# Another table of places for the steps of the second stage of a two-part attention and expert kernel

**Trace summary.** One profiled execution on the slowest core, in us unless ns is written; L12 is line 12 of the kernel. 1 busy time (PEld: TensorE's weight loads), 2 busy tenths in 40 slices (PEclk: granted clock), 3 DMA queues, 4 the chain that ended last, 5 costly groups with the idle time before them and its releaser, 6 DMA issues.

```text
span 628.7 us, 13532 instructions
## 1 busy us (share of the span) xinstructions
PE 602.0 (96%) x4724; PEld 393.0 (63%) x4724; DVE 483.7 (77%) x1797; ACT 403.4 (64%) x690; POOL 316.5 (50%) x382
## 2 busy tenths in 40 slices
PE   7999999999999999999999999999999999999895
PEld 4586644445456666666666666666666666667785
DVE  2857867958777799977999898889888978863555
ACT  3564635555646686777677768686777666775653
POOL 8140242512343556555747474557555655565853
PEclk9999967759889999999999999999999989999999
DMA  9701003302400240034003400340132000000000
GB/s 309 241 3 35 1 3 117 87 3 102 98 7 1 103 102 2 3 120 102 4 3 119 104 1 3 130 93 2 51 115 60 3 19 3 2 3 18 0 18 18
DMA packets 25269, 34.67 MB, mean 55 GB/s; under 512 B 7849, under 2 KB 14450, under 8 KB 24946
## 3 DMA queue, kind: packets, MB, share of 16 engines
q1 hardware_dynamic: 24450, 33.80, 18.5%
q10 hardware_dynamic: 752, 0.01, 0.1%
HBM read 20.17 MB, written 13.11 MB: 53 GB/s over the span
## 4 chain that ended last, share of the span: by engine, by line
PE 73%; DVE 11%; issue 3%; ACT 2%; POOL 1%; SPq 1%; DMA 0%; DVEq 0%; POOLq 0%
PE turn L1220 17%; PE turn L1211 14%; PE psV L1276 12%; PE psS L1246 7%; PE psW L1264 7%; DVE psS L1497 4%; PE turn L1177 3%; PE turn L1156 2%; PE turn L1098 2%; PE turn L1190 1%; DVE late L1562 1%; PE turn L1203 1%; PE turn L1090 1%; PE turn L1143 1%; ACT late L1362 1%
## 5 line engine op out<-in xcount | busy, mean ns | idle before, releaser
L1497 DVE CUSTOM_DVE_ANT_0 psS<-psS,maskb 128x128 f32<-128x128 f32 (+1 forms) x498 | 232.4, 518 | 47.8 <-PE psS L1246 47.0
L1404 ACT ACTIVATE prob<-psW 128x1024 f32<-128x1024 f32 (+1 forms) x192 | 182.7, 952 | 77.6 <-PE psW L1264 77.3
L1048 POOL TENSOR_SCALAR_AFFINE_SELECT prob<-prob 128x512 f32<-128x512 f32 x128 | 80.0, 635 | 169.2 <-ACT prob L1404 168.9
L1220 PE MATMUL turn<-wexp,late 128*128 128x128 f32 x1016 | 129.5, 281 | 2.0 <-DVE late L1562 1.3
L1220 PEld LDWEIGHTS turn<-wexp,late 128*128 128x128 f32 x1016 | 119.3, 193 | 12.6 <-issue 7.4
L1246 PE MATMUL psS<-kT,qT 24*128 24x256 f32 (+1 forms) x498 | 110.7, 419 | 6.2 <-DVE top L1497 4.9
L1562 DVE SCALAR_TENSOR_TENSOR late<-late,turn 128x512 f32<-128x512 f32 x128 | 87.2, 684 | 38.2 <-ACT late L1362 35.1
L1362 ACT ACTIVATE late<-turn 128x512 f32<-128x512 f32 x128 | 76.4, 600 | 43.1 <-PE turn L1211 39.4
L1264 PE MATMUL psW<-qT,kT 26*128 26x256 f32 (+2 forms) x512 | 96.7, 412 | 3.0 <-ACT prob L1404 2.0
L1276 PE MATMUL psV<-prob,va 128*32 128x512 f32 (+3 forms) x1024 | 93.9, 463 | 0.2 <-POOL prob L1048 0.2
L1062 POOL TENSOR_TENSOR late<-late 128x512 f32<-128x512 f32 x62 | 79.1, 1276 | 4.9
(11 more groups left out here) (283 smaller groups left out, 782.6 us busy)
## 6 DMA issues: line engine op xcount, KB each, us to landing
kT<-stackk SPq DMA_DIRECT2D x28, 192.0 KB
qT<-stackq SPq DMA_DIRECT2D x28, 192.0 KB
qT<-shiftT SPq DMA_DIRECT2D x256, 2.0 KB
stackk<-ks SPq DMA_DIRECT2D x7, 512.0 KB, 3.2
stackq<-qs SPq DMA_DIRECT2D x7, 512.0 KB, 3.8
prob<-in_xT SPq DMA_DIRECT2D x4, 512.0 KB, 6.3
X<-in_x SPq DMA_DIRECT2D x1, 2048.0 KB, 15.8
out<-late SPq DMA_DIRECT2D x8, 256.0 KB, 2.4
```

The costliest lines, as they stand in the source:

```text
L1048: pool.affine_select(out=blk, in_=blk, compare_op=ALU.is_ge, fill=0.0, base=0, pattern=[[0, 4], [1, P]], channel_multiplier=-1).then_inc(s ...
L1220: last = mm(into[:, D * c:D * c + D], hid[:, n % 2, k, P * c:P * c + P], wexp2[:, n, k, :], start=(k == 0), stop=(k == 1))
L1404: A(into, src, ACT.Exp).then_inc(s["exp_ready"], 1)
L1497: last = V.tensor_tensor_reduce(at, at, maskb[:, T - P * (c + 1):T], 1.0, BIG, ALU.add, ALU.max, top[:, u % 2, c, 2 * p + j:2 * p + j + 1])
```

**Old kernel.**

- time before, median of 3 runs: 627.96 us (626.74 to 630.35)
- the profiled execution's own time: 630.59 us
- its span: 628.7 us
- mean granted TensorE clock: 0.955 of full speed
- busy: TensorE matmul: 602.0 us (96%)
- busy: VectorE: 483.7 us (77%)
- busy: ScalarE: 403.4 us (64%)
- busy: GpSimd: 316.5 us (50%)

**Reference program.**

```python
h = _rmsnorm(x, g1)                                   # 16 heads of width 8, causal
scores = jnp.einsum('bqhd,bkhd->bhqk', q, k) / jnp.sqrt(jnp.asarray(hd, h.dtype))
a = jax.nn.softmax(jnp.where(causal, scores, -1e9), axis=-1)
x = x + jnp.einsum('bhqk,bkhd->bqhd', a, v).reshape(B, S, D) @ Wo
h = _rmsnorm(x, g2)                                   # 8 experts of width 256, the best 2 weighted
hid = jax.nn.silu(jnp.einsum('td,edh->teh', t, w1))
ye = jnp.einsum('teh,ehd->ted', hid, w2)
x = x + jnp.einsum('te,ted->td', combine, ye)
x = _layernorm(x)
```

**Patch.** Only the tables of places change: those of the score, maximum, weight, select and value steps, of the expert units and what follows them, of the steps around each sequence, of the first, second and last sequence apart, and of the unread products, of which there are 56 where there were 57. No instruction's work changes; what changes is the order in which each engine issues its instructions, and with it which step uses which of the three banks. Score steps mostly stand two steps apart, and the products that take the whole array stand in 192 stretches.

```diff
 AHEAD = 10
 WEIGHT_AT = [
-    0.021, -0.023, 0.172, 0.091, 0.147, 0.116,
+    0.027, 0.021, 0.35, 0.584, -0.027, 0.138,
 ]
 
 SCORE_AT = [
-    0.235, 0.285, 0.164, 0.086, 0.012, 0.113,
+    0.327, 0.427, 0.238, 0.158, 0.006, 0.3,
 ]
 
 MAXIMUM_AT = [
-    0.19, 0.195, 0.078, 0.31, 0.048, 0.568,
+    0.196, 0.307, -0.09, 0.149, 0.033, 0.499,
 ]
 
 UNIT_AT = [
-    14.615, 14.909, 15.962, 16.872, 17.392, 17.868, 20.157, 20.546, 21.905, 22.696, 23.886, 24.349, 25.857,
-    26.285, 28.022, 28.855, 29.343, 29.779, 31.595, 32.474, 33.025, 34.234, 35.443, 37.743,
+    14.423, 14.966, 15.802, 16.913, 17.881, 18.388, 19.441, 21.34, 22.265, 22.654, 23.492, 24.05, 26.046,
+    26.933, 27.947, 29.06, 28.882, 29.977, 31.735, 32.787, 33.421, 34.725, 35.761, 37.526,
 ]
 
...
 LAST_UNIT_AT = [
-    15.102, 16.675, 17.855, 19.388, 18.754, 19.517, 22.118, 23.467, 23.347, 25.286, 26.071, 26.935, 27.209,
-    28.659, 29.784, 30.91, 31.484, 31.681, 31.734, 33.031, 33.419, 36.922, 38.893, 41.644,
+    15.434, 17.664, 18.482, 18.808, 18.817, 19.814, 19.831, 21.258, 24.477, 24.95, 25.593, 26.26, 27.143,
+    27.716, 29.891, 32.27, 32.562, 35.593, 36.163, 37.291, 38.022, 38.337, 40.682, 42.376,
 ]
...
 SELECT_AT = [
-    1.98, 4.906, 5.247, 5.621,
+    0.384, 4.583, 4.815, 4.926,
 ]
 
 VALUE_AT = [
-    3.633, 6.368, 7.21, 7.5,
+    3.662, 6.981, 7.318, 7.331,
 ]
 
 OF_GROUP = {
-    "shift": -4.206, "values": -8.94,
+    "shift": -4.096, "values": -14.902,
 }
 
...
 OF_FIRST = {
-    ("qkv", 0): -30.169, ("parts", 0): -29.094, ("qkv", 1): -30.087, ("parts", 1): -27.625, ("qkv", 2): -27.803,
-    ("parts", 2): -27.458, ("qkv", 3): -26.372, ("parts", 3): -25.766,
+    ("qkv", 0): -23.998, ("parts", 0): -28.108, ("qkv", 1): -23.748, ("parts", 1): -23.918, ("qkv", 2): -23.281,
+    ("parts", 2): -21.457, ("qkv", 3): -18.006, ("parts", 3): -18.054,
 }
 
 OF_SECOND = {
-    ("next", 0): -30.218, ("nextT", 0): -23.94, ("raw", 0): -21.191, ("raw", 1): -19.238, ("raw", 2): -18.432,
-    ("store", 0): -19.758, ("stack", 0): -17.091,
+    ("next", 0): -24.238, ("nextT", 0): -22.588, ("raw", 0): -21.58, ("raw", 1): -19.469, ("raw", 2): -18.26,
+    ("store", 0): -17.37, ("stack", 0): -17.1,
 }
 
...
 EARLY = {
-    0: -42.398, 1: -23.345,
+    0: -67.058, 1: -13.273,
 }
 
 NORMALIZE_EARLY = {
-    0: 6.396, 1: -6.248,
+    0: 6.247, 1: -3.68,
 }
 
...
 UNREAD_AT = [
-    -33.991, -32.16, -28.904, -19.356, -7.869, -7.51, 0.169, 3.334, 0.778, 0.967, 1.503, 8.507, 15.245, 16.842,
-    25.465, 26.856, 28.658, 35.691, 38.732, 38.748, 11.859, -1.985, 11.472, 14.597, 10.877, 59.509, 7.139,
-    9.369, 34.613, 26.457, 6.105, 0.338, -36.215, -4.344, -4.464, -4.162, 44.483, 31.13, -35.771, 3.143, 35.189,
-    59.962, 23.707, 32.019, 59.749, 28.671, 36.811, 1.384, 15.083, 23.228, 24.305, -16.8, -37.496, 3.42, 12.547,
-    3.368, -19.129,
+    15.337, 27.387, 28.362, 24.967, 12.931, -2.126, 10.305, 2.74, -6.239, 23.752, 36.69, 24.179, 0.473, -1.761,
+    -29.92, -38.083, -43.136, 60.061, 1.967, 28.762, 25.878, -1.241, -11.266, 57.698, 7.286, 26.196, 31.789,
+    -39.899, 13.744, -39.24, 0.916, -17.238, 12.384, 32.441, 5.639, -34.331, -3.713, 38.192, -1.893, -14.908,
+    10.436, 35.515, 7.003, 4.59, 25.467, -11.702, 7.508, 8.002, 29.131, 0.7, 7.931, -30.622, -32.462, -5.653,
+    25.206, -4.798,
 ]
 
-OFFSET_EARLY = -6.602
-
-
-ROWS_FROM = -3.474
-
-ROWS_PITCH = 0.935
+OFFSET_EARLY = -4.33
+
+
+ROWS_FROM = -28.541
+
+ROWS_PITCH = 0.345
 
 
```

More of the change, by code:

```diff
@@ L610 @@
 WEIGHT_AT = [
-    0.021, -0.023, 0.172, 0.091, 0.147, 0.116,
+    0.027, 0.021, 0.35, 0.584, -0.027, 0.138,
 ]
 SCORE_AT = [
-    0.235, 0.285, 0.164, 0.086, 0.012, 0.113,
+    0.327, 0.427, 0.238, 0.158, 0.006, 0.3,
 ]
 MAXIMUM_AT = [
-    0.19, 0.195, 0.078, 0.31, 0.048, 0.568,
+    0.196, 0.307, -0.09, 0.149, 0.033, 0.499,
 ]
 UNIT_AT = [
-    14.615, 14.909, 15.962, 16.872, 17.392, 17.868, 20.157, 20.546, 21.905, 22.696, 23.886, 24.349, 25.857,
-    26.285, 28.022, 28.855, 29.343, 29.779, 31.595, 32.474, 33.025, 34.234, 35.443, 37.743,
+    14.423, 14.966, 15.802, 16.913, 17.881, 18.388, 19.441, 21.34, 22.265, 22.654, 23.492, 24.05, 26.046,
+    26.933, 27.947, 29.06, 28.882, 29.977, 31.735, 32.787, 33.421, 34.725, 35.761, 37.526,
 ]
 GATE_AT = [
-    0.502, 0.577, 0.112, 0.62, 1.22, 0.537, 1.036, 1.132, 1.256, 0.448, 0.715, 0.497, 0.375, 0.333, 1.104, 0.532,
+    -0.065, 0.881, 0.963, 0.437, 0.015, 0.356, 0.674, 1.841, 1.722, 0.531, 1.122, 0.263, 2.035, 0.358, 0.154,
+    0.167,
 ]
 SUM_AT = [
-    0.071, 0.226, 0.783, 0.269, -0.498, 0.535, 1.071, 0.42,
+    0.604, -0.03, 0.652, -0.023, -0.118, 0.515, -0.014, 0.533,
 ]
 ADD_AT = [
-    2.572, 2.972, 1.784, 1.548, 1.384, 6.117, 2.304, 0.608,
+    4.209, 2.585, 1.729, 1.129, -0.293, 4.517, 2.125, 2.013,
 ]
@@ L641 @@
 LAST_UNIT_AT = [
-    15.102, 16.675, 17.855, 19.388, 18.754, 19.517, 22.118, 23.467, 23.347, 25.286, 26.071, 26.935, 27.209,
-    28.659, 29.784, 30.91, 31.484, 31.681, 31.734, 33.031, 33.419, 36.922, 38.893, 41.644,
+    15.434, 17.664, 18.482, 18.808, 18.817, 19.814, 19.831, 21.258, 24.477, 24.95, 25.593, 26.26, 27.143,
+    27.716, 29.891, 32.27, 32.562, 35.593, 36.163, 37.291, 38.022, 38.337, 40.682, 42.376,
 ]
 LAST_GATE_AT = [
-    0.419, 0.272, -0.522, 1.218, 1.862, 1.205, 1.208, -0.414, -1.52, -0.948, -0.576, 2.088, 3.505, 6.139, 5.864,
-    2.644,
+    0.649, -0.138, -0.731, -0.487, 3.473, 9.461, 5.229, 7.0, 6.148, 5.833, 4.829, 4.57, 2.126, 1.943, 3.253,
+    4.02,
 ]
 LAST_SUM_AT = [
-    0.52, 0.095, -0.23, -0.984, -0.492, -0.003, 1.792, 1.118,
+    0.562, 2.412, 0.553, 0.626, 0.388, -0.922, 3.779, 4.082,
 ]
 LAST_ADD_AT = [
-    2.81, 5.057, 8.044, 5.819, 5.857, 5.47, 2.82, 6.957,
+    -0.041, -0.582, -0.39, 9.181, 17.469, 34.305, -6.733, 11.849,
 ]
@@ L661 @@
 SELECT_AT = [
-    1.98, 4.906, 5.247, 5.621,
+    0.384, 4.583, 4.815, 4.926,
 ]
 VALUE_AT = [
-    3.633, 6.368, 7.21, 7.5,
+    3.662, 6.981, 7.318, 7.331,
 ]
 OF_GROUP = {
-    "shift": -4.206, "values": -8.94,
+    "shift": -4.096, "values": -14.902,
 }
 TURNED = {
-    "keys": -9.987, "queries": -11.855,
+    "keys": -10.325, "queries": -11.091,
 }
-TURN_PITCH = 2.707
+TURN_PITCH = 2.537
 OF_BATCH = {
[L681 to L687, removed]
+    ("next", 0): -33.955, ("nextT", 0): -30.295, ("raw", 0): -29.083, ("raw", 1): -27.189, ("raw", 2): -26.367,
+    ("store", 0): -24.827, ("stack", 0): -24.707, ("turn", 0): 8.91, ("turn", 1): 15.27, ("turn", 2): 23.809,
+    ("turn", 3): 26.893, ("attnT", 0): 29.556, ("project", 0): 30.938, ("statistics", 0): 30.508,
+    ("moments", 0): 30.931, ("root", 0): 32.205, ("scale", 0): 33.071, ("residuals", 0): 34.504,
+    ("tokensT", 0): 35.102, ("split", 0): 35.851, ("logits", 0): 36.551, ("rank", 0): 36.668,
+    ("compare", 0): 37.014, ("combine", 0): 40.925, ("norm", 0): 65.783, ("norm root", 0): 66.458,
+    ("result", 0): 70.354,
@@ L699 @@
-    ("store", 0): -19.758, ("stack", 0): -17.091,
+    ("next", 0): -24.238, ("nextT", 0): -22.588, ("raw", 0): -21.58, ("raw", 1): -19.469, ("raw", 2): -18.26,
+    ("store", 0): -17.37, ("stack", 0): -17.1,
 }
 OF_LAST = {
-    ("turn", 0): 10.821, ("turn", 1): 17.154, ("turn", 2): 21.015, ("turn", 3): 28.513, ("attnT", 0): 29.326,
-    ("project", 0): 30.513, ("statistics", 0): 32.251, ("moments", 0): 30.364, ("root", 0): 32.532,
-    ("scale", 0): 34.31, ("residuals", 0): 30.741, ("tokensT", 0): 34.497, ("split", 0): 36.325,
@@ L707 @@
-    ("logits", 0): 37.26, ("rank", 0): 36.738, ("compare", 0): 37.68, ("combine", 0): 42.469,
-    ("norm", 0): 66.806, ("norm root", 0): 67.18, ("result", 0): 69.603,
+    ("turn", 0): 9.962, ("turn", 1): 17.502, ("turn", 2): 21.461, ("turn", 3): 26.724, ("attnT", 0): 29.911,
+    ("project", 0): 31.558, ("statistics", 0): 30.449, ("moments", 0): 30.386, ("root", 0): 30.049,
+    ("scale", 0): 33.6, ("residuals", 0): 30.011, ("tokensT", 0): 35.165, ("split", 0): 38.515,
+    ("logits", 0): 37.52, ("rank", 0): 39.249, ("compare", 0): 40.045, ("combine", 0): 43.144,
@@ L709 @@
+    ("norm", 0): 71.298, ("norm root", 0): 73.851, ("result", 0): 85.792,
 }
 NORMAL = {
-    "apply": 0.006, "deviations": 0.338, "variances": 1.143, "first root": 1.766, "offset": 2.868,
-    "normalize": 3.809,
+    "apply": 0.005, "deviations": 0.21, "variances": 1.157, "first root": 0.823, "offset": 3.077,
+    "normalize": 3.986,
 }
 EARLY = {
-    0: -42.398, 1: -23.345,
+    0: -67.058, 1: -13.273,
 }
 NORMALIZE_EARLY = {
-    0: 6.396, 1: -6.248,
+    0: 6.247, 1: -3.68,
 }
 NORMAL_FROM = {
-    2: 2.748, 3: 11.969, 4: 22.954, 5: 51.019, 6: 57.813, 7: 92.278,
+    2: 4.32, 3: 12.016, 4: 23.031, 5: 50.741, 6: 58.51, 7: 93.585,
@@ L727 @@
 }
 OTHER_HALF = {
[L731 to L735, removed]
+    ("half parts", 0): -52.447, ("half parts", 1): -66.323, ("half parts", 2): -8.996,
@@ L736 @@
+    ("half parts", 3): -9.809, ("half parts", 4): -0.107, ("half parts", 5): -4.427, ("half scores", 0): 6.304,
```

(10 more changed lines are left out.)

**Forecast.** The prediction took TensorE to bound the kernel where the change acts. Gains of 0.4 + 1.5 + 1.5 = 3.4 us, against about +1 us for the clock at the second stage's start, gave 625.5 us, range 617 to 634.

**Effect.** Change in run time: -0.89%.

The changed kernel takes 622.18 us (median of 8 runs, 620.79 to 625.2), the kernel before beside it 627.35 us (8 runs, 625.75 to 631.25): ratio 0.9911, 95% interval 0.9884 to 0.9937. The profiled execution took 625.2 us (the slowest of the eight), its span is 623.4 us, its mean granted clock 0.967.

What follows compares the result with a forecast made beforehand.

Steps and rivals of the forecast that it cites:

- Saved waits for scores and weights: TensorE's waits that the spacing of score and weight steps can reach, 6.9 us in all: about 1.5 us expected back.
- Fewer whole-array stretches: About ten whole-array stretches go, each saving twice 74 ns (once on entering, once on leaving): 1.5 us.
- The steady stretch: TensorE busy 61.89 of 63 us at full clock; only its losses between products, and the clock, can pay.
- Both terms of 1.5 us: The two gains of 1.5 us each: waits reached by score and weight spacing, and about ten whole-array stretches gone.
- The clock, counted as 1 us more time: Start of the second stage: moved unread products, row additions and normalizations can give back or take several us; counted about +1.
- the large unknown: Start of the second stage: granted clock 0.60 over 126 to 142 us, 0.89 over 142 to 205 us; about 13 us lost.
- The places of the unread products: First sequence: unread products spread differently, more ahead of its weight steps, fewer within; part of the term counted about +1.
- The term of 0.4 us for the one product less: One unread product removed, under 0.47 us, entered in the sum as 0.4 us gained.
- 0.4 x 16 + 0.11 x 63 = 13 us: Start of the second stage: missing clock share times window length, over 126 to 142 and 142 to 205 us.

**Why the time fell, and where the prediction was right and wrong.**

The kernel went from 627.35 to 622.18 us. The forecast was 625.5 us, slightly faster, in 617 to 634 us. The direction was right and the time lies in the range. The gain was twice the forecast one (5.2 us, where 2.5 us was forecast from 627.96 us), and none of the larger terms behind it came out: two gains that were counted on did not come, and gains and a loss that were not in the sum did. That the total still came out near was in good part luck.

**The main cause.** The 5.2 us are a gain of 10.8 us, less 5.6 us that one misplaced step gives back. This step is the reload of a sequence's stacked keys and queries: with it alone put back the changed kernel takes 616.54 us (median of four executions), where the kernel before takes 627.36 us (mean of its medians of 25 and 19 executions). Of the loss the sign is surer than the size: by the ratios to the kernel before it is 4.3 us, and their intervals overlap. The 10.8 us have two parts. One is the order itself. With one more unread product (a whole-array product whose result nobody reads) in each of 37 slots, from just ahead of the first sequence into the second, both profiled executions have the same mean clock, 0.985, and the new order with the reload put back takes 615.62 us and the old one 623.37 us, 8 us apart; without the added products, executions at the same clock lie 5 to 6 us apart (626.71 to 626.91 us and 620.8 us at 0.963). The other part, 3 to 6 us, is the clock: its mean over the executions is 0.960 in the kernel before and 0.973 with the reload put back. In the changed kernel as it stands, the order's own gain and the loss by the reload nearly cancel: at a clock of 0.966 to 0.970 the kernel before took 624.4 us (mean of seven executions) and the changed kernel 623.2 us (five). So most of the 5.2 us went with the clock, 0.971 on the mean of eight executions. This split is an estimate from executions that differ in their clock by themselves.

**Saved waits for scores and weights, forecast 1.5 us: wrong in sign.** The waits for maxima and exponentials went from 6.9 to 7.9 us (6.3 us with the reload put back). And a wait that was 0.7 us before, of weight products for the moves of a group's shifts, rose to 6.7 us, 4.1 us of it behind the first sequence, where the reload put back leaves 0.2. The step that failed: the sum looked only at waits that TensorE already had, and not at the order of the engine that issues the DMA, which the same places set. There the reload now stands right behind the store that it must wait for, 19.2 us of waiting in seven reloads, and the shifts stand behind the reload. The loss may be more than the wait itself: behind one of these waits, of 1.36 us, the clock fell, and stayed at 1.2 GHz for 3.4 us.

**Fewer whole-array stretches, forecast 1.5 us: nothing there.** Counted from the two orders in one way (a stretch ends where a score, weight or value step stands between whole-array steps), there are 194 stretches before and 194 after. The first product of an expert unit took 474 ns before and 489 ns after. A word in the description of a change is no difference until both versions have been counted.

**The steady stretch (sequences 2 to 5, counted from 0): it lost.** Both terms of 1.5 us are of steps that every sequence repeats, so most of their sum had to come here. In sequences 2 to 5 the changed kernel is 5.3 us slower, and still 1.6 us slower with the reload put back. That TensorE is busy 61.89 of 63 us there was read rightly: little was to be won.

**The clock, counted as 1 us more time: wrong in sign.** The forecast is 627.96 less 3.4 plus 1 us, so the 1 us stands as a loss. The clock gave back 3 to 6 us. That the start was the large unknown, with mean clocks of 0.60 and 0.89, was right. In the profiled executions the first sequence (from its first weight products on) spends 24 us at 1.2 GHz where it spent 39 us, and ends 7.7 us earlier. With the reload put back the lead there is 9.3 us; with two added unread products per slot, which hold the clock at 1.00 in both orders, 2.9 us of it stay; the rest of that lead goes with the clock, so far as the profiled executions tell.

**The places of the unread products, named first among what could move the clock: not shown to move it.** With the old 57 places put back alone the changed kernel takes 622.97 us, ratio 0.9929 (0.9888 to 0.9971) to the kernel before, where the changed kernel has 0.9911 (0.9884 to 0.9937), and the mean clock is 0.971 in both. The term of 0.4 us for the one product less is too small to be seen in this. The start's tables alone bring 0.3% (625.4 us, interval up to no gain), all the other tables alone, the misplaced reload among them, 0.4% (625.04 us).

**Not in the forecast: the tail.** Behind the last sequence's attention, 2.1 us of TensorE's waits for VectorE's gates are gone, and the tail is 1.9 us shorter; it is 1.8 to 1.9 us shorter in each of the other traces with the new tables of the last sequence, but for one whose clock was low throughout.

**What the clock costs.** The prediction priced the missing clock in full (0.4 x 16 + 0.11 x 63 = 13 us for the start's windows). One execution with the old unread places ran at a mean clock of 0.553 over a span of 871.8 us, so 390 us of clock were missing, and took 873.64 us where the median was 622.97: 251 us longer, some two thirds of the missing clock. The Trainium skill (TensorE: Matmul & The Clock Gate, Terms) prices it as the prediction did, the throttled time times the missing share of the clock; this execution does not agree, and its number decides. Why a third of it was not paid is not shown; that other engines bound part of the time is likely. In a short stretch the full price was nearly paid: in sequence 6 the kernel before has 3.4 us at the 1.2 GHz level, so 1.7 us of clock missing, and the kernel with only the start's tables new, which has the same order there and no low clock, was 1.6 us faster in it.

**Left open.** Which of the tables makes the first two sequences 5.9 us faster with two added products per slot was not separated, nor how much of it is the 3 to 4 us less at the lower level in the second; nor why sequences 2 to 5 are 1.6 us slower.

**What to carry to other kernels.**

One table of places orders every engine's queue, the one that issues DMA too: look in it for a transfer that waits for the transfer just ahead of it, since whatever stands behind it waits as well. Set landmarks in both traces and take differences by sequence before explaining a total; here gains of 11.6 us and losses of 6.3 us added up to 5.3. And where the clock differs between two versions, hold it in both with cheap whole-array products, and compare again; but ask too what these products cost each version, and compare executions of the two at the same clock.

**What the runs showed of the hardware that was not expected.**

The lower clock level can last while TensorE is almost always busy: in the kernel before it was at a mean of 0.60 from 126 to 142 us, with 15.78 of 16 us busy. 74 more whole-array products, each about 0.22 us from its start to the start of the next at full clock, lifted the first sequence to 1.00 and on balance cost the new order no time (616.54 to 615.46 us). The same order does not always get the same clock: in sequence 6 two kernels with the same steps in the same order had the same wait of 0.39 us for exponentials, behind which the clock fell for 3.4 us in the one and stayed at 1.00 in the other. And one execution of ten of a kernel passed at a mean granted clock of 0.53 to 0.56 in every window looked at from 14 us on, in a span of 871.8 us, though the kernel runs on one core and the nine other executions took 618 to 627 us. Windows of 0.2 us in it, looked at from 100 to 106 us, read 0.56 too, so that there it is no mean over longer stretches at 0.5 and at 1.00.
